# Masking 25 cross-attention tiles on GpSimd and VectorE instead of TensorE, with new step lists

### What does this kernel compute?

```python
x = x + self_attention(layernorm(x))           # causal
x = x + cross_attention(layernorm(x), ctx, causal_mask, padding_mask)
x = x + ffn(layernorm(x))                      # float16 rounding inside

# cross_attention, per batch; HD = 16
scores = einsum("bgrqd,bgkd->bgrqk", q, k) / sqrt(HD)
scores = where(causal_mask, -inf, scores)      # a 256 x 256 mask that is an input
scores = where(padding_mask, -inf, scores)
w = softmax(scores); out = einsum("bgrqk,bgkd->bgrqd", w, v)
```

### What was edited?

In 25 of the 64 cross score tiles the mask product is left out, and the exponential is masked after it has been written to `probs`. For 16 tiles (12 of batch 0 and 4 of batch 1, every second one) GpSimd multiplies the float's bits, as an int32, by 0 or 1. For 9 tiles of batch 1 VectorE takes the minimum with 3e38 where the key is kept and with 0 where it is masked. `values_group` waits for these steps too. The mask for GpSimd is a new tile; that for VectorE takes over the storage of the cross query mask; `pad_f` moves into the storage of the cross values. All five step lists are rewritten. Among other moves, the first three weight chunks are now loaded ahead of x.

```diff
+CAP = 3e38
+CAPPED_BY_POOL = [(0, 8), (0, 10), (0, 12), (0, 14), (0, 16), (0, 18), (0, 20), (0, 22), (0, 24), (0, 26), (0, 28), (0, 30), (1, 0), (1, 2), (1, 4), (1, 6)]
+CAPPED_BY_DVE = [(1, 10), (1, 12), (1, 14), (1, 16), (1, 18), (1, 20), (1, 22), (1, 24), (1, 26)]
...
+def capped_until(units, m, u):
+    return sum((n, v) < (m, u) for n, v in units)
...
 SYNC_ORDER = """
-load_x 0, load_chunk 0-2, load_biases S, load_masks, load_chunk 3, load_x 1, load_chunk 4, stack_k S0, load_pads, spill_q S0,
+load_chunk 0-2, load_x 0, load_biases S, load_pads, load_chunk 3-4, load_masks, load_output_bias S, load_x 1, stack_k S0, load_chunk 5,
...
 POOL_ORDER = """
+S1.1, clear_stack 1, set_ones 1, root C1, bias_residual C0.0, split_low 10, k_spread C1, cap_unit 0.8, cap_unit 0.10, cap_unit 0.12,
+hold_for_spread S0-1, bias_residual C0.1, cap_unit 0.14, cap_unit 0.16, cap_unit 0.18, bias_residual C1.0, cap_unit 0.20, cap_unit 0.22,
+cap_unit 0.24, cap_unit 0.26, split_low 11, cap_unit 0.28, cap_unit 0.30, head_low C0.0, cap_unit 1.0, cap_unit 1.2, bias_residual C1.1,
+cap_unit 1.4, cap_unit 1.6, head_low C0.1, ffn_root 0.0.1, ffn_root 1.0, ffn_root 1.1
...
 VECTOR_ORDER = """
+invert C0.1, max_scan C1.28-30, normalise C0.1, split_low 12, max_scan C1.31, shifts C1.1, split_low 13, add_residual C0.0, cap_unit 1.10,
+split_low 14, add_residual C0.1, ffn_stats 0.0.1, cap_unit 1.12, cap_unit 1.14, cap_unit 1.16, cap_unit 1.18, invert C1.0, cap_unit 1.20,
+cap_unit 1.22, split_low 15-16, ffn_norm 0.0.1, cap_unit 1.24, cap_unit 1.26, normalise C1.0, head_low C1.0, split_low 17-18, invert C1.1,
...
+        def exponentials_of(m, u):
+            place = (SELF.NG * B + CROSS.NG * m + u // 4) % 2
+            return probs[:, place, u % 4, :].rearrange("p (c q) -> p c q", c=DC)
+
+        def keys_of(mask, u):
+            qt, half, blocks, kt, first, last = CROSS.groups[u // 4]
+            return spread(mask[:, kt, qt * P:(qt + 1) * P], DC)
...
+            def set_keep():
+                pool.wait_ge(masks_in, 48)
+                pool.tensor_scalar(keep[:, :, :], mask_words[:, 1].bitcast(U8), -1, 1, ALU.mult, ALU.add).then_inc(keep_set, 1)
+
+            def cap_unit(m, u):
+                if (m, u) == CAPPED_BY_POOL[0]:
+                    pool.wait_ge(keep_set, 1)
+                pool.wait_ge(CROSS.exp_done, CROSS.NU * m + u + 1)
+                exps = exponentials_of(m, u).bitcast(I32)
+                pool.tensor_tensor(exps, exps, keys_of(keep, u), ALU.mult).then_inc(capped_pool, 1)
...
+            def cap_unit(m, u):
+                if (m, u) == CAPPED_BY_DVE[0]:
+                    dve.wait_ge(cap_ready, 1)
+                dve.wait_ge(CROSS.exp_done, CROSS.NU * m + u + 1)
+                dve.tensor_tensor(exponentials_of(m, u), exponentials_of(m, u), keys_of(cap, u), ALU.min).then_inc(capped_dve, 1)
...
             def score_unit(A, m, u):
-                masked = not A.causal or kt == qt
+                masked = kt == qt if A.causal else (m, u) not in CAPPED_BY_POOL + CAPPED_BY_DVE
...
             def values_group(A, m, k):
                 pe.wait_ge(A.exp_done, A.NU * m + 4 * (k + 1))
+                if not A.causal:
+                    for units, capped in ((CAPPED_BY_POOL, capped_pool), (CAPPED_BY_DVE, capped_dve)):
+                        if capped_until(units, m, 4 * (k + 1)) > capped_until(units, m, 4 * k):
+                            pe.wait_ge(capped, capped_until(units, m, 4 * (k + 1)))
```

More of the change, by code:

```diff
@@ L99 @@
-stack_q C0.0, spill_shift C0.0, stack_shift C0.0, spill_k C1, load_output_bias C, stack_q C0.1, spill_shift C0.1, stack_shift C0.1,
-spill_q C1, stack_k C1, stack_q C1.0, spill_shift C1.0, stack_shift C1.0, stack_q C1.1, load_chunk 12-13, spill_shift C1.1, load_chunk 14,
-stack_shift C1.1, load_chunk 15, load_ffn_biases, load_chunk 16-27
+load_chunk 0-2, load_x 0, load_biases S, load_pads, load_chunk 3-4, load_masks, load_output_bias S, load_x 1, stack_k S0, load_chunk 5,
+spill_q S0, stack_q S0.0, spill_shift S0.0, load_biases C, load_chunk 6, stack_q S0.1, stack_shift S0.0, spill_shift S0.1, stack_shift
@@ new lines @@
+S0.1, load_chunk 7, spill_q S1, load_chunk 8, spill_shift S1.0, stack_q S1.0, stack_shift S1.0, stack_q S1.1, load_chunk 9,
+load_output_bias C, stack_k S1, spill_shift S1.1, stack_shift S1.1, spill_k C0, stack_k C0, spill_q C0, stack_q C0.0-1, load_chunk 10-11,
+spill_shift C0.0, stack_shift C0.0, spill_shift C0.1, stack_shift C0.1, load_ffn_biases, load_chunk 12, spill_k C1, spill_q C1, stack_k
+C1, stack_q C1.0, spill_shift C1.0, stack_shift C1.0, load_chunk 13, stack_q C1.1, load_chunk 14, spill_shift C1.1, load_chunk 15,
@@ L102 @@
+stack_shift C1.1, load_chunk 16-27
 """
 POOL_ORDER = """
[L104 to L107, removed]
+root S0, set_blocks, set_keep, set_causal, split_low 3, bias_residual S0.0, root S1, split_low 4-5, query_mask 0, bias_residual S0.1,
@@ new lines @@
+bias_residual S1.0, split_low 6, query_mask 1, split_low 7, k_spread C0, split_low 8-9, root C0, clear_stack 0, set_ones 0, bias_residual
+S1.1, clear_stack 1, set_ones 1, root C1, bias_residual C0.0, split_low 10, k_spread C1, cap_unit 0.8, cap_unit 0.10, cap_unit 0.12,
+hold_for_spread S0-1, bias_residual C0.1, cap_unit 0.14, cap_unit 0.16, cap_unit 0.18, bias_residual C1.0, cap_unit 0.20, cap_unit 0.22,
+cap_unit 0.24, cap_unit 0.26, split_low 11, cap_unit 0.28, cap_unit 0.30, head_low C0.0, cap_unit 1.0, cap_unit 1.2, bias_residual C1.1,
@@ L108 @@
+cap_unit 1.4, cap_unit 1.6, head_low C0.1, ffn_root 0.0.1, ffn_root 1.0, ffn_root 1.1
 """
 SCALAR_ORDER = """
-turned_high S0.0, split_high 0, turned_high S0.1, split_high 1-2, v_bias S0, k_high S0, q_high S0.0, split_high 3, q_high S0.1,
-turned_high S1.0-1, shift_copy S0.0, split_high 4, k_high S1, v_bias S1, shift_copy S0.1, split_high 5, q_high S1.0-1, exponential S0.0-6,
-split_high 6, exponential S0.7-8, shift_copy S1.0, exponential S0.9, k_high C0, head_high S0.0, exponential S0.10-11, head_high S0.1,
@@ L113 @@
[L113 to L120, removed]
@@ L121 @@
-split_high 27, gelu 26-27
+split_high 0, turned_high S0.0-1, split_high 1-2, k_high S0, v_bias S0, split_high 3, q_high S0.0-1, turned_high S1.0-1, shift_copy S0.0,
+split_high 4-5, v_bias S1, k_high S1, shift_copy S0.1, q_high S1.0-1, exponential S0.0-1, split_high 6, exponential S0.2-4, split_high 7,
+exponential S0.5, shift_copy S1.0, exponential S0.6-11, k_high C0, head_high S0.0-1, shift_copy S1.1, split_high 8, exponential S1.0,
+split_high 9, exponential S1.1-4, v_bias C0, exponential S1.5, turned_high C0.0-1, exponential S1.6-7, q_high C0.0-1, exponential S1.8,
@@ new lines @@
+head_high S1.0, exponential S1.9-11, head_high S1.1, shift_copy C0.0, k_high C1, exponential C0.0, v_bias C1, exponential C0.1-3,
+split_high 10, exponential C0.4-7, turned_high C1.0, exponential C0.8, turned_high C1.1, exponential C0.9-10, shift_copy C0.1, q_high
+C1.0, split_high 11, q_high C1.1, exponential C0.11-26, shift_copy C1.0, exponential C0.27-28, head_high C0.0, exponential C0.29-31,
+exponential C1.0-7, split_high 12-13, exponential C1.8, head_high C0.1, exponential C1.9-11, shift_copy C1.1, exponential C1.12,
@@ L122 @@
+split_high 14, exponential C1.13-15, split_high 15, exponential C1.16-23, split_high 16, exponential C1.24-31, ffn_turned 0-1, head_high
+C1.0, split_high 17-18, gelu 0-3, head_high C1.1, split_high 19, gelu 4-5, split_high 20-21, gelu 6-9, split_high 22, ffn_turned 2, gelu
+10, ffn_turned 3, gelu 11-12, split_high 23, gelu 13-15, split_high 24-25, gelu 16-18, split_high 26, gelu 19-20, split_high 27, gelu
+21-27
 """
 VECTOR_ORDER = """
-norm_stats S0, clear_blocks 0, norm_apply S0, turned_low S0.0, split_low 0, turned_low S0.1, split_low 1, set_idents, split_low 2,
@@ L125 @@
[L125 to L136, removed]
@@ L137 @@
-split_low 19, hidden 3-4, ffn_stats 1.0, hidden 5-6, split_low 20-21, hidden 7, add_residual C1.1, ffn_stats 1.1, ffn_norm 1.0,
-hidden 8-9, split_low 22, hidden 10, ffn_norm 1.1, split_low 23, hidden 11-16, split_low 24, hidden 17-22, split_low 25-26, hidden 23-26,
-split_low 27, hidden 27
+clear_blocks 0-1, norm_stats S0, set_idents, norm_apply S0, split_low 0, turned_low S0.0-1, split_low 1, k_low S0, split_low 2, v_for_use
+S0, k_spread S0, set_masks, q_low S0.0, norm_stats S1, max_scan S0.0, q_low S0.1, max_scan S0.1-2, norm_apply S1, max_scan S0.3-4, shifts
@@ new lines @@
+S0.0, max_scan S0.5-7, turned_low S1.0-1, max_scan S0.8-10, k_low S1, max_scan S0.11, shifts S0.1, v_for_use S1, q_low S1.0, k_spread S1,
+max_scan S1.0-1, q_low S1.1, max_scan S1.2-3, shifts S1.0, max_scan S1.4-5, invert S0.0, normalise S0.0, max_scan S1.6-9, head_low S0.0,
+max_scan S1.10-11, k_low C0, invert S0.1, shifts S1.1, normalise S0.1, add_residual S0.0, head_low S0.1, add_residual S0.1, norm_stats C0,
+norm_apply C0, v_for_use C0, turned_low C0.0-1, invert S1.0, normalise S1.0, max_scan C0.0, q_low C0.0, max_scan C0.1-2, q_low C0.1,
@@ new lines @@
```

(61 more changed lines are left out.)

11 lines of the change are left out of this document (removed).

### Where does the old version spend its time?

One profiled execution on the slowest core, in us unless ns is written; L12 is line 12 of the kernel. 1 busy time (PEld: TensorE's weight loads), 2 busy tenths in 40 slices (PEclk: granted clock), 3 DMA queues, 4 the chain that ended last, 5 costly groups with the idle time before them and its releaser, 6 DMA issues.

```text
span 252.0 us, 3945 instructions; the slowest of 8 cores (247.4 to 252.0 us)
## 1 busy us (share of the span) xinstructions
PE 232.6 (92%) x1312; PEld 157.6 (63%) x1312; DVE 167.7 (67%) x560; ACT 119.4 (47%) x198; POOL 76.2 (30%) x76
## 2 busy tenths in 40 slices
PE   7678997998898798999999999999999999999992
PEld 7575683454657354666753445453588889998881
DVE  6599944686365989798399978747388661315045
ACT  2361414371271711185565658769966362532220
POOL 6004329568829450016960002521001010000003
PEclk9999997999999999999999999999999999999997
DMA  6863599559358395491079178251235533202004
GB/s 155 237 196 70 133 184 231 142 102 300 89 121 155 104 218 60 82 117 16 5 202 138 21 100 193 68 186 48 86 98 183 184 119 86 79 7 83 0 3 166
DMA packets 25956, 30.03 MB, mean 119 GB/s; under 512 B 3272, under 2 KB 15304, under 8 KB 25928
## 3 DMA queue, kind: packets, MB, share of 16 engines
q1 hardware_dynamic: 25936, 29.78, 49.6%
HBM read 23.71 MB, written 5.87 MB: 117 GB/s over the span
## 4 chain that ended last, share of the span: by engine, by line
PE 62%; DVE 5%; issue 2%; POOL 1%; ACT 1%; POOLq 0%; DVEq 0%
PE up L1133 12%; PE down L1149 11%; PE proj L939 7%; PE score L1075 7%; PE max L1047 6%; PE score L1078 5%; PE heads_ps L1100 4%; PE sums_ps L1100 4%; PE proj L1009 2%; DVE max L834 1%; PE proj L1014 1%; POOL wq L563 1%; DVE x_keep L923 1%; PE max L1075 1%; DVE e L920 1%
## 5 line engine op out<-in xcount | busy, mean ns | idle before, releaser
L834 DVE CUSTOM_DVE_ANT_0 max<-max,mask_q 128x256 f32<-128x256 f32 x128 | 50.3, 453 | 3.5 <-issue 3.4
L674 ACT ACTIVATE probs<-score,padc_f 128x512 f32<-128x512 f32 x56 | 36.9, 685 | 16.3 <-PE score L1078 14.0
L1133 PE MATMUL up<-xf,w0r 128*128 128x256 f32 (+1 forms) x224 | 33.1, 299 | 0.0
L1047 PE MATMUL max<-cross_k_blocks,q 128*128 128x512 f32 x64 | 30.4, 500 | 2.4 <-DVE cross_row_max L834 1.6
L1133 PEld LDWEIGHTS up<-xf,w0r 128*128 128x128 f32 x224 | 30.5, 190 | 3.3 <-ACT xf L690 0.8
L1149 PE MATMUL down<-w1r,hid 128*128 128x512 f32 x128 | 32.3, 394 | 0.0
L907 DVE CAST hid<-h 128x256 fp32r<-128x256 f16 (+1 forms) x28 | 8.6, 309 | 28.3 <-ACT h L701 25.3
L1075 PE MATMUL score<-cross_q_stack,cross_k_stack 97*128 97x512 f32 x56 | 25.6, 478 | 0.3 <-issue 0.2
L1149 PEld LDWEIGHTS down<-w1r,hid 128*128 128x128 f32 x128 | 23.1, 188 | 4.4 <-issue 0.3
L701 ACT ACTIVATE h<-up,bias 128x256 f16<-128x256 f32 (+1 forms) x28 | 13.9, 502 | 25.0 <-PE up L1133 23.7
L939 PE MATMUL proj<-wo,ht 128*128 128x512 f32 x96 | 24.0, 398 | 1.6 <-DVE ht L890 1.5
(11 more groups left out here) (144 smaller groups left out, 407.3 us busy)
## 6 DMA issues: line engine op xcount, KB each, us to landing
stage<-in_w SPq DMA_DIRECT2D x16, 512.0 KB, 3.9
self_q_stack<-self_q_rows SPq DMA_DIRECT2D x12, 256.0 KB, 7.0
cross_q_stack<-cross_q_rows SPq DMA_DIRECT2D x12, 256.0 KB, 7.4
self_q_rows<-q SPq DMA_DIRECT2D x8, 256.0 KB, 3.5
cross_q_rows<-q SPq DMA_DIRECT2D x8, 256.0 KB, 3.3
x_keep<-in_x SPq DMA_DIRECT2D x4, 256.0 KB, 5.9
probs<-in_self_wq SPq DMA_DIRECT2D x2, 512.0 KB, 10.1
stage<-in_ctx_t SPq DMA_DIRECT2D x2, 512.0 KB, 6.7
```

What stands on the lines that cost most here:

```text
L674: act.activation(probs[:, place, u % 4, :], score_bank(A, m, u)[1][:, :], ACT.Exp, bias=pad, scale=A.scale).then_inc(A.exp_done, 1)
L834: mx = dve.tensor_tensor_reduce(one, one, mask_q[m][:, qt, :], 1.0, -FLOOR, ALU.add, ALU.max, A.row_max[:, qt, blk + j, c:c + 1])
L1047: mm = pe.matmul(out, q_parts[m][0][:, c, qt * P:(qt + 1) * P], A.k_blocks[m][:, blk:blk + nb, 0:width], start=True, stop=not A.causal)
L1133: mm = pe.matmul(up_ps[n % 2][:, t0 * P:t1 * P], w0r[f // 4 % 3][h][:, k, f % 4 * P:(f % 4 + 1) * P], xf[:, k, t0 * P:t1 * P], start=(k == ...
```

### What were the times without the change?

| What | Value |
|---|---|
| Measured time, median of 3 | 253.01 us (252.9 to 264.74) |
| Span of the profiled execution, slowest of 8 cores | 252.0 us (cores: 247.4 to 252.0) |
| TensorE matmul busy | 232.6 us (92%), 1312 instructions |
| VectorE busy | 167.7 us (67%) |
| ScalarE busy | 119.4 us (47%) |
| GpSimd busy | 76.2 us (30%) |

### Did it help?

Slower: a run takes 9.9% more time than it did.

The changed kernel takes 278.23 us in the median of 4 runs (276.81 to 279.03). Against the runs of before that were taken beside it the ratio is 1.0986, with a 95% interval of 1.0922 to 1.1049: about 10% slower. The forecast was 248.8 us.

A forecast was written before the change was run, and what follows sets the result against it. TensorE was taken to bound the kernel where the change acts. From 253.0 us, 5.75 us of mask products came off and 1.5 us of losses on VectorE and ScalarE went back on: 248.8 us, range 246.0 to 252.8.

The forecast's parts named there:

- The first loads counted as zero: Kernel start: TensorE idle 4.9 of the first 20 us; later x and earlier query weights count zero, within 2 us.
- The saving of 5.8 us, less 1.5: Cross scores: 25 mask products of 0.23 us leave TensorE, 5.75 us saved; 1.5 us of it lost to VectorE and ScalarE.
- GpSimd's idle time: From 130 to 165 us: GpSimd busy 5.67 of 35 us, room for 16 integer products of some 19 us.
- 1 us for VectorE's own masking: From 130 to 165 us: VectorE, busy 30.37 of 35 us with maxima TensorE waits for, loses about 1 us of the saving.
- The 0.5 us that was taken off for ScalarE in the last stretch: From 163 to 179 us: 9 products worth 2.1 us barely fit ScalarE's 2.6 us of slack; 0.5 us off.
- The rival that was named: Capped groups hold an exponential buffer over 1 us longer, about seven groups, x 2 us late: 256.3 us; slower by over 2%: 0.06.

### Why was the prediction wrong?

**The main cause.** The kernel became slower because the rewritten list of DMA issues lets TensorE stand still, three times for a long stretch, while what it needs lies behind bulk transfers. The kernel before with nothing changed but that list took 277.7 us, near the 278.2 us of the whole change; the changed kernel with three places of that list put back took 258.6; and with all the new lists but no masking moved the lowest time was 276.6, for 276.8 of the change. On cores that ran undisturbed (quiet cores), the median spans are 247.6 us before, 273.9 changed, 270.2 with the new DMA list alone and 253.6 with the three places put back.

**The step that failed: the first loads counted as zero, "within 2 us either way".** The forecast saw that x now comes behind three weight chunks, and let the later x and the earlier query weights cancel. They didn't: x reached VectorE at 10.3 us where it had been there at 3.6, and the first turn started at 13.8 us for 7.1. Made alone in the kernel before, that move cost 7.0 us on quiet cores. It isn't made up later, because the start is a chain (statistics, root, normalise, turn, project) with x at its head; for the first weights TensorE had waited only 1.1 and 1.5 us in the kernel before.

**The step that was missing: the other DMA issues.** The forecast read the masking and the first loads and took the rest of the list as harmless. With x first and all else of the new order, the kernel before was 18.4 us slower on quiet cores. The worst place is the shift of the first cross tile: 16 KB behind 2.5 MB, 9.7 us to land instead of 1.4, and TensorE idle for 6.8 us. The self keys of batch 1, issued 12 us after the queries of that batch where it had been 3, cost it 3.9 us.

**What wasn't priced: the clock behind a wait.** TensorE's granted clock, 0.99 in the mean before, was 0.93 after on the profiled core. After the 6.8 us of waiting for the shift it was 0.65 over the next 7.7 us, and matmuls took 0.43 us for 0.24. Over the span, 20.4 us of added idle time came with about 10.4 us more for the same matmuls. This is why a loss in waits of 20 us, less 5.8 us of products saved, ends at 25.

**The saving of 5.8 us, less 1.5.** Its size was right: the products are gone, at 0.23 us each. Its return was not. In the changed kernel nothing of it is left (272.5 us without the masking and 273.9 with it, on quiet cores), and even with the three DMA places put back the masking brings no more than about 1 us, which isn't clear of the noise (253.6 with it, and 254.6 without it, the median of eight spans from 251.8 to 256.6).

The forecast counted GpSimd's idle time, found room, and allowed 1 us for VectorE's own masking. What it left out is that the mask passes push GpSimd's other work back. A weight split moved from 124 to 144 us (without and with the masking, both with the three places put back) and came to lie beside two VectorE products, which took 3.5 us in place of 0.8. The Trainium skill has a rule for this (SBUF — State Buffer, "Who interferes with whom"): a VectorE instruction with two SBUF inputs contends with a GpSimd instruction that reads SBUF, over a shared port pair, which is an exclusive lock. The trace agrees in the size: 2.7 us more, about one weight split of 2.55 us on GpSimd.

In the changed kernel TensorE then waited 2.5 us for the row maxima behind those products and ran the next 5.8 us at a granted clock of 0.50, an estimated 5.4 us in all, nearly what the products save. With the new lists and no masking TensorE was busy 59.3 us of the 60 from 140 to 200 us, at a granted clock of 1.00 (core 4). The 0.5 us that was taken off for ScalarE in the last stretch was measured by no run.

**The rival that was named, and why it wasn't this one.** The forecast's way to a slower kernel was that the masked groups hold the exponentials' two places for over 1 us longer each, 256.3 us with the late x. In the changed kernel no wait of TensorE names a masked tile, though eight groups hold tiles that GpSimd masks in 1290 ns each. It does happen when the steps are placed badly: with the masking put into the old lists TensorE waited up to 4.2 us for a single masked tile, and even the better of two placings ran at 256.0 us on quiet cores.

**What stays open.** With the three places put back, the kernel is still 6.0 us slower than before on quiet cores, and 7.0 with the masking taken out as well. So the rest lies in the new lists, or in the moved storage, which both of these kernels keep, and not in the masking. The spreading of the self keys, which the new lists put beside GpSimd's passes whatever the DMA order, and waits of up to 4.5 us for the self row maxima are part of it, but no run measured what each of them costs. Nor did a run put back the self keys and the first cross shift one at a time; what each of the two is worth is read from the waits only.

### What carries over to other kernels?

When a diff rewrites the order of the DMA issues, read that list first and ask of each small transfer on a critical path how many bytes now stand in front of it; 16 KB behind 2.5 MB cost more than 25 matmuls could save. A pass moved to an idle engine is worth what the bound engine doesn't give back in waits: find out which operations of its neighbours it will run beside, and where the engine's other passes are pushed to. And step lists that wait on each other can't be exchanged one by one as an experiment; put single places back instead.

### What did the runs show that was not expected?

- A wait of TensorE costs more than its length. A 6.8 us wait was followed by 7.7 us at a granted clock of 0.65, in which a score matmul took 0.43 us for 0.24. A wait of 2.5 us had a slow stretch behind it too: 5.8 us at 0.50.
- A GpSimd pass can stretch VectorE operations that touch nothing of its data: the spreading of the self keys took 1178 ns an operation in the changed kernel and 343 before. Three of them, 0.86 us in all before, took 4.09 us beside a GpSimd weight split of 2.40 us and a residual pass of 1.36 us. The maxima on VectorE, which take one of their two inputs from PSUM, kept their 452 ns in the mean, and took 0.43 to 0.47 us beside mask passes.
